# Expert reloads spread over the last attention step, and a re-ordered first projection

## What was changed

Seven things are changed together. (1) `act_load_experts`: ScalarE issued the reloads of experts 1, 2, 4 and 5 in slots 1 to 4 of the last step; now experts 1, 2 and 4 are issued in slots 5, 8 and 11, the bias rows come before expert 3 behind the step, expert 5 is issued at the start of the expert stage, and experts 6 and 7 one tile later each. (2) The four first projections (keys and queries of both units, step 0) get a bank each, two of them the value banks, and are made for both units together, the first half of each piece by piece as the weights' pieces arrive; keys come first, then queries, then values. Before, the order was unit 0, values, unit 1. (3) The first stacking is issued half by SyncE and half by ScalarE. (4) In steps 0 and 1 the projections of the next step start two slots later. (5) The loads of `cross_v` go from SyncE's queue to ScalarE's. (6) VectorE's `row_hot` and `tokens` come one slot later at the end of the last step, and GpSimd's `row_hot` and a row norm come before the last head's normalisation. (7) At the start, the fourth projection is split before the output weights' last pieces.

```diff
--- before.py
+++ after.py
@@ -147,7 +147,7 @@
     rest = [p for p in pieces if p[0] in ("p", "v")]
     total, done = sum(p[3] for p in rest), 0
     out_slots = OUT_SLOTS[with_rows]
-    first = out_slots[1] if with_output else out_slots[0]
+    first = out_slots[1] if with_output else out_slots[0] + 2
     for what, f, m, cost in pieces:
         if what in ("y", "c", "x", "l", "g"):
             n = TURN_SLOTS["rows" if with_rows else nxt][(what, f)]
@@ -466,7 +466,13 @@
                 last = nc.tensor.matmul(ps, lhs, rhs, start=first, stop=end)
             return last
 
-        def projection(kind, f):
+        def projection_bank(s, f):
+
+            if isinstance(s, int) and s == 0:
+                return (proj_bank[0], proj_bank[1], value_bank[0], value_bank[1])[f]
+            return proj_bank[f % 2]
+
+        def projection(s, kind, f):
 
             what, unit = FILLS[f]
             w = weights[slots_of(kind)[what]]
@@ -474,7 +480,7 @@
             found = []
             for cc in range(2):
                 o = P * (2 * unit + cc)
-                found += three_passes(proj_bank[f % 2][:, cc * S:cc * S + S],
+                found += three_passes(projection_bank(s, f)[:, cc * S:cc * S + S],
                                       lambda hl, c: w[:, hl, c, o:o + P], lambda hl, c: src[:, hl, c, :])
             return found
 
@@ -626,9 +632,25 @@
                         pe.wait_ge(rows_added, (s - 3) * 2 + f + 1)
                 else:
                     pe.wait_ge(v_copied, s * 2 + f - 1)
-            last = run(projection(kind, f)[at:at + 1])
+            last = run(projection(s, kind, f)[at:at + 1])
             if at == 23:
                 last.then_inc(qk_full, 1)
+
+        def pe_first_projections(pe):
+
+
+            pe.wait_ge(x_lo, 2)
+            for what, fs in (("k", (0, 2)), ("q", (1, 3))):
+                matmuls = {f: projection(0, "self", f) for f in fs}
+                for c in range(KC):
+                    pe_wait_weights(pe, "self", what, 0, c)
+                    for f in fs:
+                        run(matmuls[f][3 * c:3 * c + 3])
+                for f in fs:
+                    last = run(matmuls[f][3 * KC:])
+                    if f < 2:
+                        last.then_inc(qk_full, 1)
+            last.then_inc(qk_full, 2)
 
         def pe_wait_weights(pe, kind, what, s, chunk=KC - 1):
 
@@ -689,7 +711,9 @@
         def pe_values(pe, i, kind, g):
 
             unit, c = divmod(g, 2)
-            if c == 0 and not (isinstance(i, int) and i == 0):
+            if c == 0 and isinstance(i, int) and i == 0:
+                pe.wait_ge(qk_lo, 4)
+            elif c == 0:
                 pe.wait_ge(att_lo, i * 2 + unit - 1)
             if c == 0:
                 pe.wait_ge(v_placed[unit], i * 16 + 16)
@@ -807,7 +831,7 @@
         def projection_split(eng, s, kind, f, is_act):
             what, unit = FILLS[f]
             plane = PLANE[what]
-            ps = proj_bank[f % 2]
+            ps = projection_bank(s, f)
             if is_act:
                 eng.wait_ge(qk_full, s * 4 + f + 1)
                 if not (isinstance(s, int) and s == 0 and unit == 0):
@@ -990,22 +1014,20 @@
 
         def act_load_experts(act, n):
 
-            if n == 1:
+            if n == 5:
                 act.wait_ge(qk_full, 4 * STEPS)
                 act.wait_ge(v_full, 2 * STEPS)
-                act.wait_ge(x_turned, 2 * STEPS)
-                act.wait_ge(c_turned, 2 * B)
                 for k in range(2):
                     act.wait_ge(split_out[k], 16 * 14)
-            if n in (1, 2, 3, 4):
-                load_expert(act, (1, 2, 4, 5)[n - 1])
+            if n in (5, 8, 11):
+                load_expert(act, {5: 1, 8: 2, 11: 4}[n])
             if n == H + 1:
-                act.wait_ge(folded, EARLY)
-                load_expert(act, 3)
-            if n == H + 2:
                 act.wait_ge(scored, head(STEPS - 1, H - 1))
                 act.wait_ge(turned, head(STEPS - 1, 13))
                 act.dma_start(be_rows[:, :, :], a["expert_bias"].rearrange("(a e) d -> a e d", a=1).broadcast_to((P, NE, D))).then_inc(be_in, 16)
+            if n == H + 2:
+                act.wait_ge(folded, EARLY)
+                load_expert(act, 3)
 
         def act_step(act, i, kinds):
             before2, before, kind, nxt = kinds
@@ -1023,6 +1045,9 @@
                     act_keep_sum(act, n)
                 if not nxt:
                     act_load_experts(act, n)
+                if isinstance(i, int) and i == B - 1 and n == 0:
+                    act.wait_ge(qk_full, 4 * B)
+                    load_matrix(act, "cross_v")
                 m = n - LC
                 if m % 4 == 3 and m < H:
                     if m >= 0:
@@ -1291,7 +1316,7 @@
                 if summed[1] and n <= H:
                     dve_recip(dve, *summed)
 
-                if n == 0:
+                if n == 0 and not (isinstance(i, int) and i == 0):
                     fill_done(dve, i - 1, kind, "p", 3, False)
                 for what, f in leaves_at(end, n - 1):
                     if (what, f) != ("p", 3):
@@ -1323,10 +1348,11 @@
                     for k in range(*PLACE_AT.get(n, (0, 0))):
                         dve_place(dve, 0, k)
                     if n == H - 1:
-                        dve_row_hot(dve, 0)
                         for k in range(2):
                             dve_gate(dve, EARLY - 1, k)
                     if n == H:
+                        dve_row_hot(dve, 0)
+                    if n == H + 1:
                         dve_tokens(dve, 0)
                     if n in (H + 1, H + 2):
                         for k in range(2 * (n - H), 2 * (n - H) + 2):
@@ -1391,12 +1417,12 @@
             before2, before, kind, nxt = kinds
             _, end = schedule(i, nxt, before2)
             for n in range(H):
+                if not nxt and n == H - 1:
+                    pool_row_hot(pool)
+                    pool_rstd(pool, i - 1)
                 pool_norm(pool, i, kind, n)
                 if before2 and n == end[("o", 3)] + 4:
                     pool_rstd(pool, i - 2)
-                if not nxt and n == H - 1:
-                    pool_row_hot(pool)
-                    pool_rstd(pool, i - 1)
                 for m in LO_AT.get((i, n), []) if isinstance(i, int) else []:
                     if JOBS[m][3] == "pool":
                         weight_lo(pool, m, "pool")
@@ -1448,16 +1474,22 @@
                 wait_alone(sp, (bias_scaled, s - B))
             sp.dma_start(mask_u8[:, :, :], a["mask"][s - B, 0:S, 0:S].rearrange("(t p) k -> p t k", p=T)).then_inc(mask_in, 16)
 
+        def stack_head(eng, s, unit, j):
+            if isinstance(s, int) and s == 0 and unit == 0 and j >= 2:
+                eng.wait_ge(qk_lo, 2)
+            for role, planes in enumerate((slice(0, 3, 2), slice(1, 3), slice(0, 4, 3))):
+                eng.dma_start(stacks[unit][HD * role:HD * role + HD, j, :, :].bitcast(F32),
+                              qk[HD * j:HD * j + HD, planes, :].bitcast(F32)).then_inc(stacked[unit], 16)
+
         def stack_unit(sp, s, unit):
 
             wait_alone(sp, (qk_lo, s * 4 + 2 * unit + 2))
             if unit == 1 or not (isinstance(s, int) and s == 0):
                 if not (isinstance(s, int) and s == 0):
                     sp.wait_ge(scored, s * H - (0 if unit else 8))
-            for j in range(HC):
-                for role, planes in enumerate((slice(0, 3, 2), slice(1, 3), slice(0, 4, 3))):
-                    sp.dma_start(stacks[unit][HD * role:HD * role + HD, j, :, :].bitcast(F32),
-                                 qk[HD * j:HD * j + HD, planes, :].bitcast(F32)).then_inc(stacked[unit], 16)
+            heads = range(2) if isinstance(s, int) and s == 0 and unit == 0 else range(HC)
+            for j in heads:
+                stack_head(sp, s, unit, j)
 
         def store_rows(sp, i, kind):
             sp.wait_ge(rows_normed, i + 1)
@@ -1482,9 +1514,6 @@
             if i == 0:
                 load_matrix(sp, "cross_k")
                 load_matrix(sp, "cross_q")
-            if i == B - 1:
-                sp.wait_ge(qk_full, 4 * B)
-                load_matrix(sp, "cross_v")
             if i == B:
                 load_matrix(sp, "cross_o")
             if i == B + 1:
@@ -1674,12 +1703,10 @@
                     nc.scalar.activation(comb_x[:, t % CX_RING, :], comb_x[:, t % CX_RING, :], ACT.Identity,
                                          bias=m_shift[:, t:t + 1], scale=m_rstd[:, t:t + 1]).then_inc(m_normed, 1)
 
-            act.wait_ge(index_ready, 1)
-            act.wait_ge(ends_ready, 2)
-            load_expert(act, 6)
             hi(0)
-            act.wait_ge(o_full, 2 * STEPS)
-            load_expert(act, 7)
+            act.wait_ge(x_turned, 2 * STEPS)
+            act.wait_ge(c_turned, 2 * B)
+            load_expert(act, 5)
             for f in range(2):
                 rows_split(act, 6, f, True)
```

(20 more changed lines are left out.)

## What the kernel has to compute

```python
def attn(x):                       # self
    Q, K, V = heads(x @ Wq.T + bq), heads(x @ Wk.T + bk), heads(x @ Wv.T + bv)
    s = Q @ K.T / sqrt(32) + prior_lambda * gaussian
    return merge(softmax(s) @ V) @ Wo.T + bo
def ffn(x):
    top, idx = top_k(x @ Wg.T + bg, 2)
    w = softmax(top)
    return sum_k w[k] * (x @ We[idx[k]] + be[idx[k]])
x = layernorm(x + attn(x))
x = layernorm(x + cross_attn(x, ctx, causal))
x = layernorm(x + ffn(x))
```

## Where the time went without the edit

| | |
|---|---|
| median of 3 runs | 899.71 us (898.5 to 903.34) |
| the profiled execution, its own time | 904.57 us |
| its span in the profile | 902.6 us |
| busy: TensorE, VectorE, ScalarE, GpSimd | 86%, 66%, 53%, 49% |
| DMA | 166.60 MB, mean 185 GB/s |
| queue of SyncE (q1) | 118.83 MB |
| queue of ScalarE (q10) | 24.12 MB |
| one expert reload | 2,048 KB, 7 of them, median 11.3 us to landing |
| stack copies | 384, median 2.9 us to landing |

### One profiled run, no edit

How to read it: one execution, slowest core, us unless ns; L and a number is a source line. 1 busy time by engine, 2 the same in 40 slices (tenths; PEclk the granted TensorE clock), 3 DMA queues, 4 the chain that set the end, 5 groups by cost and what they waited for, 6 DMA issues and landing times. The chain is left out here.

```text
span 902.6 us, 19485 instructions
## 1 busy us (share of the span) xinstructions
PE 773.5 (86%) x5840; PEld 645.0 (71%) x5840; DVE 591.6 (66%) x2258; ACT 474.1 (53%) x1511; POOL 442.1 (49%) x633
## 2 busy tenths in 40 slices
PE   5788899999999999998999999998276999988720
PEld 4667788888888888887788788786254787866510
DVE  4365787777867677777877877786173556456545
ACT  4465777777676676666665665666241211112202
POOL 0144556546465363656656455463135456645512
PEclk9899999999999999999999999999577999999975
DMA  7675577876877566576565857657818744577763
GB/s 212 159 200 126 153 209 212 230 194 170 239 197 178 131 177 160 143 178 179 151 165 153 214 129 190 174 137 257 273 50 333 269 158 152 167 228 233 205 184 114
DMA packets 83385, 166.60 MB, mean 185 GB/s; under 512 B 14624, under 2 KB 39552, under 8 KB 82144
## 3 DMA queue, kind: packets, MB, share of 16 engines
q1 hardware_dynamic: 71232, 118.83, 49.6%
q10 hardware_dynamic: 5184, 24.12, 7.9%
q0 software_dynamic: 6880, 22.55, 7.7%
HBM read 75.51 MB, written 36.96 MB: 125 GB/s over the span
## 5 line engine op out<-in xcount | busy, mean ns | idle before, releaser
L885 ACT ACTIVATE probs<-probs,neg_max 112x224 f32<-112x224 f32 (+1 forms) x512 | 229.1, 451 | 90.2 <-DVE neg_max L1063 82.1
L1349 POOL TENSOR_TENSOR probs<-probs,recip 112x448 f32<-112x448 f32 x128 | 118.8, 933 | 159.8 <-DVE recip L1085 159.8
L1346 POOL TENSOR_TENSOR probs<-probs,recip 112x112 f32<-112x112 f32 (+1 forms) x256 | 114.6, 471 | 161.6 <-DVE recip L1085 161.4
L1063 DVE CUSTOM_DVE_ANT_0 probs<-score_bank,late_bias 112x224 f32<-112x224 f32 (+1 forms) x384 | 126.5, 366 | 98.7 <-PE turn_bank L681 96.4
L466 PE MATMUL proj_bank<-src_x,weights 128*128 128x224 f32 x1152 | 153.3, 284 | 7.5 <-DVE weights L864 3.8
L466 PEld LDWEIGHTS proj_bank<-src_x,weights 128*128 128x128 f32 x1152 | 140.6, 197 | 11.1 <-issue 6.2
L681 PE MATMUL turn_bank<-ident,probs 112*112 112x112 f32 x896 | 131.8, 264 | 11.4 <-ACT probs_t L897 5.8
L669 PE MATMUL score_bank<-stack 96*112 96x224 f32 (+1 forms) x512 | 99.7, 277 | 27.3 <-DMA stack<-qk 19.3
L669 PEld LDWEIGHTS score_bank<-stack 96*112 96x112 f32 x512 | 82.0, 180 | 41.1 <-DMA stack<-qk 19.6
L466 PE MATMUL proj_bank<-weights,attended 128*112 128x512 f32 x384 | 105.8, 418 | 4.3 <-DVE src_x L792 2.0
L899 DVE COPY probs_t<-turn_bank 112x448 f32<-112x448 f32 (+1 forms) x192 | 107.3, 559 | 0.0
(11 more groups left out here) (172 smaller groups left out, 1256.6 us busy)
## 6 DMA issues: line engine op xcount, KB each, us to landing
stack<-qk SPq DMA_DIRECT2D x384, 112.0 KB, 2.9
experts<-split_experts ACTq DMA_DIRECT2D x7, 2048.0 KB, 11.3
split_experts<-early_stage SPq DMA_DIRECT2D x20, 512.0 KB, 4.0
values<-values_next SPq DMA_DIRECT2D x32, 224.0 KB, 4.5
x_rows<-rows SPq DMA_DIRECT2D x16, 448.0 KB, 4.3
comb_y<-y_rows SPq DMA_DIRECT2D x16, 448.0 KB, 7.1
raw_early_stage<-in_experts ACTq DMA_DIRECT2D x20, 256.0 KB, 5.0
split_experts<-late_stage SPq DMA_DIRECT2D x8, 512.0 KB, 5.0
```

Of the source, the lines that this page charges most:

```text
L885: last = nc.scalar.activation(probs[:, r, qt, 0:w], probs[:, r, qt, 0:w], ACT.Exp, bias=neg_max[:, r, qt:qt + 1], scale=-1.0, accum_out=ro ...
L1063: last = nc.vector.tensor_tensor_reduce(probs[:, r, qt, 0:w], score_bank[n % 2][0:T, qt * S:qt * S + w], bias[:, qt, 0:w], -SCALE, -MASKED ...
L1346: last = nc.gpsimd.tensor_tensor(probs[:, r, qt, 0:w], probs[:, r, qt, 0:w], recip[:, r, qt:qt + 1].broadcast_to((T, w)), ALU.mult)
L1349: last = nc.gpsimd.tensor_tensor(probs[:, r], probs[:, r], recip[:, r, :].rearrange("p (a b) -> p a b", b=1).broadcast_to((T, NT, S)), ALU ...
```

## Timing with the edit

The edit saved 3.3% of the run time.

The changed kernel takes 870.9 us (median of 4 runs, 870.37 to 872.46) where the kernel before takes 901.5 us beside it: a ratio of 0.9667, 95% interval 0.9631 to 0.9702, or 30.6 us less by the two medians. The forecast was 878 us in a range of 867 to 889. The profiled execution of the changed kernel took 872.46 us and its span is 870.5 us, against 904.57 and 902.6 before.

A forecast was written before the change was run, and what follows sets the result against it. The prediction took the kernel to be held up by DMA at the end of attention, with TensorE over 90% busy after the start's waits. Sum: 899.7 - 17 - 1 - 6 + 2 = about 878 us, range 867 to 889.

The forecast's parts named there:

- the main cause: Last attention step: four early 2 MB reloads delay the small stack copies; about 17 of TensorE's 19.3 us wait come back.
- the term of the start: First steps: earlier first product and scores, less ScalarE waiting for unit 1's stacks; together about 6 us saved.
- the expert stage: Behind the last step: one more 2 MB expert reload shares the DMA engines with the gathers; 2 us lost.
- The clock behind the stall: Last attention step: 1 us more back for the half clock TensorE was left with after the stack wait.
- The first scores: Start: unit 0's stacks start later but on two queues, so first scores come 2 to 3 us earlier.
- the gap ahead of the values: Start: TensorE's gap of 2.4 us before the values goes.
- one wait of 5.6 us: Start: ScalarE stood 5.6 us for unit 1's stacks; early splits and later projection slots should remove most of it.
- The claim that a shift carries through: After the start: TensorE is over 90% busy from there on, so an earlier start carries through; together about 6 us.
- The way to a slower kernel: Expert stage: spread reloads meet gathers, bias rows, last experts; TensorE waits 20 us or more; 905 us, slower by over 0.5% 0.03.

The follow-up runs named there:

- The start alone: The changed kernel with the reloads, the `cross_v` loads and the late `row_hot` order put back as before; 895.37 us beside 904.22 us, ratio 0.9916.

## Review

### Why the prediction was right, and in which terms it was wrong

The prediction said 878 us, 22 us less than before; the measured gain is 30.6 us. The range held it, with the direction and the main cause right; the term of the start was too small, and that of the expert stage had the wrong sign.

**The main cause: reloads in front of the stack copies.** The prediction said that four expert reloads of 2 MB, issued in the first slots of the last attention step, hold up the small copies that stack queries and keys for heads 8 to 15, and that about 17 of TensorE's 19.3 us of waiting would come back. That is the main cause of the measured gain. First the twelve copies and the first reload in the kernel before, then in the changed kernel:

```profile
615.53 8.09 SPq L1459 DMA_DIRECT2D stack<-qk  x12
618.03 0.34 ACTq L989 DMA_DIRECT2D experts<-split_experts  x1
```

```profile
607.91 7.67 SPq L1481 DMA_DIRECT2D stack<-qk  x12
621.17 0.34 ACTq L1013 DMA_DIRECT2D experts<-split_experts  x1
```

Before, three reloads (618.03, 619.41 and 622.48 us) were issued among the twelve copies; now the first comes 5.6 us behind the last copy. The stretch of the step that holds TensorE's wait went from 30.1 to 13.0 us, 17.2 us less, and was 13.0 to 13.4 us in every version that moved the reloads; it stayed at 30.8 us in one that had everything of the new start but kept the reloads. With the reloads alone moved, the kernel took 16.8 us less than before (ratio 0.9814), and the copies' longest time to landing fell from 25.4 to 4.4 us. It isn't the volume: four reloads in one burst, issued in slots 5 to 8, gave 14.6 us of gain, with the DMA engines full for 20 us and TensorE busy for 18.3 of them; the copies had landed by then, none in over 4.6 us.

That the forecast 17 and the measured 17.2 us agree so well is partly luck. The prediction kept 2 us for a reload that might still be in the copies' way. None was, and no wait of TensorE for the stacks is left in that stretch; instead it waits 3.4 us for VectorE and ScalarE there, where it waited 1.0. The Trainium skill, DMA: Bandwidth & Descriptors, "Queues, rings and completion order", states that the queues of SyncE and ScalarE share the same 16 engines, which take turns between them packet by packet; the trace agrees in that a copy on SyncE's queue was slowed by loads on ScalarE's. How the turns are taken no run here shows.

**The clock behind the stall.** The prediction gave 1 us for the half clock that TensorE was left with after the wait. In the first two traces the stretch behind it was 1.9 us shorter (11.2 to 9.2 us), with a mean granted clock of 0.78 before and 0.97 after. But it took 12.5 to 12.6 us at about 0.7 in three other executions whose stall was gone too, and 9.0 us at 1.00 in the one that had the new start and kept the stall. So this term is an accident of the execution; no effect of the change is shown.

**The start.** The prediction gave about 6 us, for first scores 2 to 3 us earlier and for a wait of ScalarE behind them. The start alone was worth 7.6 us (ratio 0.9916; its interval, 4.6 to 10.5 us, holds the 6 as well). The traces show more: the store of the first rows was issued at 140.56 us where it had been 150.35, 9.8 us earlier, and over all traces at 140.4 to 141.5 with the new start and at 149.1 to 152.5 with the old. The first scores came 2.9 us earlier, as forecast, although the gap ahead of the values, which was to go, only shrank from 2.4 to 1.1 us. The term that was too small is ScalarE's waiting behind them. The prediction counted one wait of 5.6 us, for the stacks of heads 8 to 15. ScalarE's waits of the kernel before from 30 to 90 us were

```profile
ACT qk L787 <- DMA stack<-qk: 12.1, 2, 6.5
ACT probs L885 <- DVE neg_max L1063: 3.9, 5, 1.6
ACT values_next L906 <- DMA values<-values_next: 3.8, 1, 3.8
```

and of the changed kernel

```profile
ACT qk L811 <- PE proj_bank L466: 6.5, 6, 2.0
ACT probs L909 <- DVE neg_max L1088: 5.1, 6, 1.9
ACT values_next L930 <- PE proj_bank L466: 1.6, 2, 1.1
ACT qk L811 <- DMA stack<-qk: 1.1, 1, 1.1
```

Two waits for stacks and one for values, 15.9 us in all, became 1.1 us; what ends ScalarE's waits now is mostly TensorE and VectorE. All its waits of these 60 us together went from 25.1 to 15.5 us. How much of that reached TensorE is not measured step by step; no run tried the parts of the new start by themselves.

**The claim that a shift carries through.** Right for the most part: of 9.8 us of lead, 7.6 us arrived at the last step. The other 2.2 us were lost between 400 and 490 us: in four of the five traces with the new start the granted clock was 0.83 or 0.84 over 410 to 420 and over 440 to 450 us; in the fifth, and in all three with the old start, it was 1.00, and that fifth execution reached the last step 3 to 4 us ahead of the other four, with its whole lead (10.9 us). So the claim holds where the clock does; why it fell in the four is not shown.

**The expert stage: the step that failed.** The prediction said that one more reload behind the step would meet the gathers and cost 2 us. From the index product to the third tile's product the kernel gained 6.8 us (5.1 and 1.7), gave back 1.4 us after it, and so was 5.4 us better, not 2 us worse. Three things made it up.

First, what stands in front of the first gather. In the kernel before:

```profile
682.96 0.34 ACTq L1008 DMA_DIRECT2D be_rows<-in_expert_bias  x1
...
685.80 0.33 ACTq L989 DMA_DIRECT2D experts<-split_experts  x1
...
686.66 1.23 POOL L1718 DMA_INDIRECT rows_x<-x_rows,from_row  x1 [1.49 <-DVE from_row L1269]
```

and in the changed kernel:

```profile
654.07 0.34 ACTq L1013 DMA_DIRECT2D experts<-split_experts  x1
...
658.68 1.23 POOL L1750 DMA_INDIRECT rows_x<-x_rows,from_row  x1 [1.49 <-DVE from_row L1294]
```

The bias rows and expert 6, 2 MB each, had been issued 3.7 and 0.9 us ahead of the first gather, and TensorE waited 4.4 us for it. Now the nearest load ahead of it is expert 3, by 4.6 us; the bias rows go out 10 us ahead, expert 6 comes behind the first product (672.01 us), and the wait is 1.3 us. With experts 5 and 6 put ahead of the first tile, and the bias rows left early, it was 4.8 us. From the issue of the first gather to TensorE's first use of its rows it took 9.0 to 9.3 us in the four versions with a reload issued within 2 us of the gather, and 5.5 to 7.0 us in the other four. So bulk loads directly in front of the gather are shown to cost this wait; how much of the 4.4 us was expert 6 and how much the bias rows no run tells.

Second, the new order at the end of the last step (VectorE's `row_hot` a slot later, GpSimd's ahead of the last normalisation) saves about 2 us net: with the old one put back, index to gathered rows took 11.8 us for 8.9 to 9.2.

Third, and here the prediction's thought may be right, the later reloads seem to meet the gathers of the tiles behind: with the reloads alone changed, the last stretch grew from 193.7 to 196.5 us, and in the changed kernel to 195.0, 1.4 to 3 us. That these are the gathers is not shown, for TensorE's waits for gathered rows in that stretch did not grow (6.0 us before, 6.0 with the reloads alone changed, 5.3 in the changed kernel).

The prediction asked how many bytes fall behind the step, and not which transfer stands directly in front of which; it also gave nothing to the reordering on VectorE and GpSimd.

**The way to a slower kernel**, in which the spread reloads meet the gathers, the bias rows and the last experts and cost TensorE 20 us or more in the expert stage, did not come about. From 655 us to the end of the changed kernel TensorE waits 6.6 us in all for gathered rows, at most 1.8 us at a time, and none of its waits is for an expert or the bias rows.

**What stays open.** Reloads alone and start alone give 16.8 and 7.6 us, the new `row_hot` order some 2 us more by the traces; the whole gives 28 to 31 us. The remaining 2 to 4 us are within the uncertainty of the ratios together, and the traces show differences of that size by TensorE's clock alone. The bias rows, the `cross_v` loads on the other queue and the later projection slots of steps 0 and 1 were not tried by themselves.

### What to carry to other kernels

Where TensorE waits for small copies while a bulk load fills the DMA engines, look at when the load was issued, not at how large it is: here moving it four slots back was worth about 15 us without spreading it at all. Place a bulk load behind the copies that the next slots need, and away from the first gather of a stage, whose wait nothing yet hides. When forecasting the worth of a start, add up every wait of every engine in the first steps, not the longest one.

### What the runs showed of the hardware

- Equal code differed by 3.4 us in one stretch with TensorE's granted clock (9.1 us at 0.97, 12.5 us at 0.70), and single runs of one kernel spread by up to 8.7 us (869.59 to 878.29). The 10 us ahead of that stretch were alike in the two executions (TensorE busy for 7.6 us of them, at 0.68 ahead of the short one and 0.70 ahead of the long one), and it was busy throughout the stretch itself; what decides between the two is not shown. An effect of 2 us needs the trace here; the times of four runs don't show it.
- A burst of four reloads without stack copies beside it ran at 422 to 424 GB/s; in the kernel before, with the copies in among them, the windows from 630 to 650 us showed 362 and 303 GB/s.
- A VectorE operation of 0.18 us took 2.27 us beside a GpSimd addition over 1,024 columns, over twelve times its own length.
- Copies of 112 KB, with a median of 2.3 to 2.7 us to landing, took up to 25.4 us when reloads of 2 MB had been issued among them on the other queue, and at most 5.0 us when the reloads came behind them.
